# Edge positions beside the second round of values, and the order of GpSimd's work, in a two-layer graph transformer

## The diff under test

The 40 keys are handled in 10 groups of 4 and no longer in 4 groups of 10. The positions are computed between the evictions of the second round of values (`values`, d == 1), one group after each tile, and no longer between those of pair 1's queries and keys. The masks and counts move to the columns of each row block that the first three pairs do not fill. GpSimd makes 24 pieces ahead of slot 4's low half and 30 ahead of slot 5's, and begins to scatter after slot 5; before, it made 5 pieces and began to scatter ahead of slot 3's low half.

```diff
@@ -38,7 +38,7 @@
 NBK = 2 * NB
 NST = 118
 BW = HN + 1
-GK = 10
+GK = NBK // NT
 OUTS_AT = [5 * u // 2 + 1 for u in range(4 * NT)]
 assert NST * ST >= EDGES + NBK * (ST - 1) - ST + 1 and NST % 2 == 0 and NBK % GK == 0
 
@@ -168,9 +168,8 @@
         rec = SR(S1 + 22912, F32, ET, 2, parts=EP)
         pos = SR(S1 + 24192, U32, ET, parts=EP)
         minus = SR(S1 + 24832, F32, NST * ST * 2 // 128)
-        mask = R1(0, F16, NBK, ET, parts=EP)
-        cum = R1(12800, F16, NBK, ET, parts=EP)
-        spot = [R1(25600 + 6400 * j, F32, GK, ET, parts=EP) for j in range(2)]
+        mask, cum = ([R1(4096 * c + at, F16, GK, ET, parts=EP) for c in range(NT)] for at in (1536, 2816))
+        spot = [SR(S1 + 18432, F32, GK, ET, parts=EP)] + [R1(4096 * c + 1536, F32, GK, ET, parts=EP) for c in range(NT - 1)]
         ones, lower = SR(S1 + 26752, F32, 128), SR(S1 + 27264, F32, 128)
         small, key_ids = R2(10496, F32, 12, NBK, parts=EP), R2(12416, F32, NBK, parts=EP)
         smalli = R2(12576, I32, NBK, parts=EP)
@@ -811,11 +811,11 @@
 
         GB = (TILE0["mix1_out"] + 4 * NT) % 4
 
-        PIECE_END = {0: 0, 1: 5, 2: 12, 3: 21, 4: 28, 5: 38, 6: 52, 7: PIECES}
-        AFTER_SLOT = {5: 2, 6: 3, 8: 4, 9: 5, 11: 6}
-
-        def pieces_of(p):
-            return range(PIECE_END[p - 1], PIECE_END[p])
+        PIECES_TO = {2: 10, 3: 24, 4: 30, 5: 35, 6: 40, 8: 45, 9: 50, 11: 55, 12: PIECES}
+        EDGES_TO = {5: 24, 6: 48, 7: 62, 8: 86, 9: 110, 10: 124, 11: 148, 12: ET}
+
+        def upto_slot(table, n):
+            return range(max([0] + [e for k, e in table.items() if k < n]), table.get(n, 0))
 
         def soft_tiles(soft, p, T, b, s):
 
@@ -1450,22 +1450,16 @@
             def low_part(n):
                 pool.wait_ge(w_high, 2 * n - 2)
                 split_low(n % 2, 2048)
-            for n in range(2, 12):
+            for n in range(2, 13):
                 low_part(n)
-                if n == 2:
-                    for k in pieces_of(1):
-                        piece(k)
+                if n == 5:
                     pool.wait_ge(e_pos, 1)
                     pool.wait_ge(e_clear, 16)
-                for t in range((n - 2) * ET // 10, (n - 1) * ET // 10):
+                for t in upto_slot(EDGES_TO, n):
                     g.indirect_dma_start(edges_d, bass.IndirectOffsetOnAxis(pos[:, t:t + 1], 0),
                                          rec[:, t, :], None).then_inc(e_moved, 16)
-                if n in AFTER_SLOT:
-                    for k in pieces_of(AFTER_SLOT[n]):
-                        piece(k)
-            low_part(12)
-            for k in pieces_of(PAIRS - 1):
-                piece(k)
+                for k in upto_slot(PIECES_TO, n):
+                    piece(k)
             pool.wait_ge(b_loaded, 32)
 
             def scale(i):
@@ -1605,8 +1599,8 @@
                 sp.wait_ge(pw_split, p + 1)
                 sp.dma_start(moe_d[p // 8, :, at:at + PIECE], psh[p % 2]).then_inc(pw_saved[p % 2], 16)
                 sp.dma_start(moe_d[p // 8, :, at + 2048:at + 2048 + PIECE], psl[p % 2]).then_inc(pw_saved[p % 2], 16)
-            def save_pieces(p):
-                for k in pieces_of(p):
+            def save_pieces(n):
+                for k in upto_slot(PIECES_TO, n):
                     if k == PIECES - 8:
                         load_scale()
                     piece_save(k)
@@ -1630,15 +1624,10 @@
                 sp.dma_start(bc_d[:, NT * r:NT * r + NT, NODES:NP], zeros).then_inc(bc_saved, 16)
             for k in range(2):
                 piece_load(k)
-            for p in range(1, PAIRS):
-                if p == 1:
-                    save_pieces(p)
-                if p > 1 and (3 * p + 6) // 2 - (3 * p + 3) // 2 == 2:
-                    load_slot((3 * p + 4) // 2)
-                if p < PAIRS - 1:
-                    load_slot((3 * p + 6) // 2)
-                if p > 1:
-                    save_pieces(p)
+            for n in range(2, 13):
+                if 3 < n + 1 < 13:
+                    load_slot(n + 1)
+                save_pieces(n)
             for s in range(2):
                 sp.wait_ge(pw_saved[s], 16 * PIECES)
             load(sp, 13, wst[:, 0:2048], A["w_gnn0"][1])
@@ -1759,22 +1748,23 @@
                 stat(i)
 
             def mark(c):
-                v.tensor_tensor(mask[:, c * GK:(c + 1) * GK], keyf.unsqueeze(1).to_broadcast([EP, GK, ET]),
+                v.tensor_tensor(mask[c], keyf.unsqueeze(1).to_broadcast([EP, GK, ET]),
                                 key_ids[:, c * GK:(c + 1) * GK].unsqueeze(2).to_broadcast([EP, GK, ET]), ALU.is_equal
                                 ).then_inc(e_mask, 1)
 
             def count(c):
                 dve.wait_ge(e_mask, c + 1)
-                group = mask[:, c * GK:(c + 1) * GK].rearrange("p b t -> p (b t)")
-                ch.link(v.tensor_tensor_scan(cum[:, c * GK:(c + 1) * GK].rearrange("p b t -> p (b t)"),
-                                             group, group, 0.0, ALU.add, ALU.max))
+                group = mask[c].rearrange("p b t -> p (b t)")
+                ch.link(v.tensor_tensor_scan(cum[c].rearrange("p b t -> p (b t)"), group, group, 0.0, ALU.add, ALU.max))
+                v.tensor_copy(small[:, 1, c * GK:(c + 1) * GK], cum[c][:, :, ET - 1]).then_inc(e_ends, 1)
 
             def spots(c):
-                for b in range(c * GK, (c + 1) * GK):
-                    m = stt(spot[min(c, 1)][:, b - c * GK], cum[:, b], small[:, 8, b:b + 1], mask[:, b], ALU.add, ALU.mult)
+                for b in range(GK):
+                    at = c * GK + b
+                    m = stt(spot[c][:, b], cum[c][:, b], small[:, 8, at:at + 1], mask[c][:, b], ALU.add, ALU.mult)
                 ch.link(m)
                 if c > 0:
-                    ch.link(v.tensor_tensor(spot[0], spot[0], spot[1], ALU.add))
+                    ch.link(v.tensor_tensor(spot[0], spot[0], spot[c], ALU.add))
             for i in range(NT + 3):
                 if i < NT:
                     if i + 2 < NT:
@@ -1785,18 +1775,21 @@
                 if i == NT:
                     dve.wait_ge(const_ready, 1)
                 if i >= NT:
-                    mark(i - NT)
-            mark(3)
+                    for c in range(3 * (i - NT), 3 * (i - NT) + 3):
+                        mark(c)
+            mark(NT - 1)
             T0 += NT
-            for c in range(2):
+            for c in range(5):
                 count(c)
             qk0_dve_one(dve, 0, T0, 0)
-            count(2)
+            for c in range(5, 8):
+                count(c)
             qk0_dve_one(dve, 0, T0, 1)
-            count(3)
+            for c in range(8, NT):
+                count(c)
             qk0_dve_one(dve, 0, T0, 2)
+            dve.wait_ge(e_ends, NT)
             groups = [small[:, j].rearrange("p (a b) -> p a b", b=GK) for j in range(2)]
-            ch.link(v.tensor_copy(small[:, 1], cum[:, :, ET - 1]))
             ch.link(v.tensor_copy(groups[0][:, :, 0:1], groups[1][:, :, 0:1]))
             v.tensor_tensor(groups[0][:, :, 1:GK], groups[1][:, :, 1:GK], groups[1][:, :, 0:GK - 1],
                             ALU.subtract).then_inc(e_total, 1)
@@ -1821,17 +1814,16 @@
                 ch.link(v.tensor_scalar(small[:, 11, 0:1], small[:, 10, 0:1], float(NBK - 1), float(HP), ALU.min, ALU.mult))
                 v.tensor_copy(st_col, small[:, 11, 0:1]).then_inc(st_made, 1)
 
-            def place_edges(t):
-                if 1 <= t <= 4:
-                    spots(t - 1)
-                if t == 5:
+            def values(dve, d, T):
+                for i in range(NT):
+                    v0_dve_one(dve, d, T, i)
+                    if d == 1:
+                        spots(i)
+                if d == 1:
                     ch.link(v.tensor_reduce(posf, spot[0].rearrange("p b t -> p t b"), AX.X, ALU.add))
                     v.tensor_copy(pos, posf).then_inc(e_pos, 1)
                     supertiles()
-
-            def heads(dve, p, T):
-                qk0_dve(dve, p, T, place_edges if p == 1 else None)
-            mix0(dve, v0_dve, heads, attn_dve)
+            mix0(dve, values, qk0_dve, attn_dve)
             dve.wait_ge(fold_out, NGR)
             T0 = TILE0["gnn0"]
```

More of the change, by code:

```diff
@@ L320, in build_program @@
         e_sums = sem("e_sums")
+        e_ends = sem("e_ends")
         e_mask, st_made, st_moved = sem("e_mask"), sem("st_made"), sem("st_moved")
```

## The program it belongs to

```python
xn = layernorm(x)
qkv = xn @ W_qkv                       # 16 heads of 64
attn = relu(q @ k.T * 64 ** -0.5) @ v  # first attention, before its norm and output projection
...
# both graph convolutions sum messages over the edges (src, dst, edge_type)
out = segment_sum(msg, row)
...
# the expert weights W1, W2 are used at the very end
y = relu(xm @ W1) @ W2
```

## Baseline

| what | value |
|---|---|
| time, median of 3 runs | 2280.74 us (2280.06 to 2281.73) |
| the profiled execution's own time | 2280.91 us |
| its span in the trace | 2279.1 us |
| PE busy | 2091.0 us (92%) |
| DVE busy | 1233.8 us (54%) |
| POOL (GpSimd) busy | 1084.2 us (48%) |
| ACT busy | 745.9 us (33%) |
| PE's longest wait for an eviction of queries and keys (line 637) | 7.9 us |

### Its profile

How to read it: one execution, slowest core, us unless ns; L and a number is a source line. 1 busy time by engine, 2 the same in 40 slices (tenths; PEclk the granted TensorE clock), 3 DMA queues, 4 the chain that set the end, 5 groups by cost and what they waited for, 6 DMA issues and landing times.

```text
span 2279.1 us, 41575 instructions
## 1 busy us (share of the span) xinstructions
PE 2091.0 (92%) x16528; PEld 1439.8 (63%) x16528; DVE 1233.8 (54%) x2218; ACT 745.9 (33%) x1090; POOL 1084.2 (48%) x797
## 2 busy tenths in 40 slices
PE   5979999999999989969989989989999999976997
PEld 5536565565458867734545567747877888864665
DVE  5881554445568799965534622436445534285332
ACT  4243554445554444420130502211211222051332
POOL 5457778788855401025503862025224425422554
PEclk8989999999999999979999999989999999987999
DMA  3311332341454301060001021200100100376886
GB/s 136 82 34 39 85 76 48 85 112 44 125 142 129 120 30 38 2 205 19 19 0 49 24 72 36 85 28 29 56 28 28 46 1 29 117 295 198 150 154 110
DMA packets 106982, 176.89 MB, mean 78 GB/s; under 512 B 31057, under 2 KB 76248, under 8 KB 100542
## 3 DMA queue, kind: packets, MB, share of 16 engines
q1 hardware_dynamic: 89966, 145.63, 20.0%
q0 software_dynamic: 16848, 28.90, 7.4%
HBM read 120.82 MB, written 53.49 MB: 76 GB/s over the span
## 4 chain that ended last, share of the span: by engine, by line
PE 77%; DVE 10%; POOL 5%; issue 4%; ACT 2%; DMA 2%; DVEq 0%; POOLq 0%; ACTq 0%; SPq 0%
PE ps L481 18%; PE ps L483 18%; PE ps L484 18%; PE pt L691 5%; PE ps L675 3%; DVE RB L772 2%; PE pt L869 1%; DVE RB L1739 1%; PE ps L1114 1%; PE pt L675 1%; PE ps L1116 1%; PE ps L1115 1%; PE pt L1095 1%; POOL RB L1523 1%; PE ps L1146 1%
## 5 line engine op out<-in xcount | busy, mean ns | idle before, releaser
L481 PE MATMUL ps<-WR,RB 128*128 128x256 f16 (+2 forms) x2280 | 642.8, 282 | 17.1 <-DVE SR L1739 10.0
L483 PE MATMUL ps<-WR,RB 128*128 128x256 f16 (+2 forms) x2280 | 642.0, 282 | 0.0
L484 PE MATMUL ps<-WR,RB 128*128 128x256 f16 (+2 forms) x2280 | 641.7, 281 | 0.0
L481 PEld LDWEIGHTS ps<-WR,RB 128*128 128x128 f16 x2280 | 224.6, 99 | 66.1 <-issue 15.5
L481 PE MATMUL ps<-RB,WR 128*128 128x512 f16 (+1 forms) x720 | 245.2, 341 | 9.5 <-DVE RB L433 7.4
L484 PEld LDWEIGHTS ps<-WR,RB 128*128 128x128 f16 x2280 | 224.4, 98 | 44.2 <-issue 1.0
L483 PEld LDWEIGHTS ps<-WR,RB 128*128 128x128 f16 x2280 | 224.9, 99 | 42.2 <-issue 0.8
L1394 POOL TENSOR_TENSOR WR<-WR,units 128x3072 f32<-128x3072 f32 (+2 forms) x18 | 81.4, 4522 | 353.1 <-PE ps L481 348.1
L1401 POOL TENSOR_TENSOR WR<-WR 128x2048 f16<-128x2048 f32 (+2 forms) x40 | 189.0, 4724 | 125.6 <-ACT WR L588 124.0
L484 PE MATMUL ps<-RB,WR 128*128 128x512 f16 (+1 forms) x720 | 245.1, 340 | 0.0
L483 PE MATMUL ps<-RB,WR 128*128 128x512 f16 (+1 forms) x720 | 245.1, 340 | 0.0
(11 more groups left out here) (336 smaller groups left out, 4047.1 us busy)
## 6 DMA issues: line engine op xcount, KB each, us to landing
WR<-in_w_moe SPq DMA_DIRECT2D x64, 256.0 KB, 3.4
moe_split<-WR SPq DMA_DIRECT2D x128, 128.0 KB, 1.8
RB<-moe_split SPq DMA_DIRECT2D x8, 2048.0 KB, 13.4
WR<-in_w_mix SPq DMA_DIRECT2D x12, 1024.0 KB
WR<-in_w_mix SPq DMA_DIRECT2D x8, 1536.0 KB
RB<-in_x SPq DMA_DIRECT2D x18, 512.0 KB, 6.1
WR<-in_w_out SPq DMA_DIRECT2D x8, 1024.0 KB
RB<-counts SPq DMA_DIRECT2D x10, 640.0 KB, 4.7
```

The source lines that it names most:

```text
L481: m = nc.tensor.matmul(o, ah, bh, start=(k == 0), stop=False)
L483: nc.tensor.matmul(o, ah, bl, start=False, stop=False)
L484: m = nc.tensor.matmul(o, al, bh, start=False, stop=(k == n - 1))
```

## On the chip

Run time stayed within half a per cent, up by 0.45%.

| what | before | after |
|---|---|---|
| time, median of 10 and 9 runs | 2280.76 us (2279.12 to 2282.45) | 2289.61 us (2286.74 to 2296.42) |
| the profiled execution's own time | 2280.91 us | 2296.73 us |
| its span in the trace | 2279.1 us | 2294.9 us |
| VectorE busy | 1233.8 us | 1270.7 us |
| TensorE busy | 2091.0 us | 2097.1 us |

The kernel got slower: the ratio to before is 1.0045, with a 95% interval of 1.0033 to 1.0056. The runs also spread more, over 9.7 us where those of before spread over 3.3; three of the nine took 2286.7 to 2288.1 us, three 2293.6 to 2296.4. The profiled execution is slower than all of them, 7 us above the median, so a second trace of the same kernel is read further down.

A forecast was written before the change was run, and what follows sets the result against it. TensorE bounds this part, stopped by VectorE evictions or late weight splits; some 15 us freed are lost to slot 4, leaving 2280.7 + 5 = 2285.7 us. Predicted 2285 us, between 2276 and 2291.

The forecast's parts named there:

- The change frees some 15 us at pair 1: Attention of pair 0 follows pair 1's projections sooner; some 15 us freed, second values ending near 182 us instead of 197.02.
- What ends the gain is slot 4: Pair 2's weights, split near 201.5 us behind 24 pieces: TensorE begins pair 2 4 us late, perhaps 1 us more for clock.
- Four position operations and an addition take 4.5 us: Beside the second values (2.6 us a tile), VectorE falls behind, finishing near 205 us; four banks spare TensorE most waiting.
- The strongest way to the other side: Pieces at their bare 3.35 us, undelayed by loads, split slot 4 near 185 us: about 12 us gained, 2269 us.

## Review

### Why the prediction was right or wrong

The main cause: GpSimd now makes 24 weight pieces ahead of slot 4's split and beside the positions. That pays the gain back in two ways at once: slot 4 comes late for TensorE, and VectorE's position operations are slowed. The changed kernel was traced twice, in an execution of 2296.73 us and in one of 2287.74 us. The place where pair 2's last tile is evicted shows the loss, each figure from one trace:

| kernel | slot 4 split at | positions done at | pair 2's last tile | against before |
|---|---|---|---|---|
| before | 189.03 us | 133.2 us | 222.38 us | |
| positions moved, GpSimd resting beside them, slot 4 early | 169.77 | 190.8 | 207.83 | -14.5 us |
| the same, slot 4 late | 194.54 | 187.1 | 222.17 | -0.2 |
| slot 4 early, pieces beside the positions | 169.54 | 215.3 | 225.85 | +3.5 |
| the change, second trace | 199.04 | 216.6 | 227.22 | +4.8 |
| the change, first trace | 195.75 | 223.4 | 235.14 | +12.8 |

The late slot alone takes the whole gain: with GpSimd at rest beside the positions and the split at 194.54 us, 14.3 of 14.5 us are gone. In the second trace of the change the split ends at 199.04 us, TensorE waits for it (10.7 us) and for none of VectorE's evictions of pair 2, and the loss of 4.8 us is the slot's alone. In the first trace, the slot by itself would have brought pair 2's last tile to 223.2 us (its first tile came at 203.00 us, and the pair takes 20.2 us from there), 0.8 us late; the other 12 us are VectorE's. Its position operations read two operands from SBUF and take 379 ns in the median beside a resting GpSimd, 1194 ns beside pieces, so that it left pair 2's evictions until 224.01 us. By itself, with an early slot, this overlap takes 18.0 us and so the whole gain too (225.85 against 207.83 us). GpSimd's new order without the move of the positions shows the same price: the positions then ended at 153.3 us and not 133.2, and the kernel took 2300.99 us against 2281.73. The kernel took 2289.61 us against 2280.76; with neither late slot nor overlap it took 2273.57 us against 2281.73.

Point by point:

- "The change frees some 15 us at pair 1": right. 13.4 us came there, and 14.5 us at pair 2's last tile where nothing else was in the way; the second values then ended at 182.5 us, as forecast. The finer count costs 2.4 us of it: 10 groups of 4 keys brought pair 1's first tile from 95.89 to 98.33 us; with 4 groups of 10 and GpSimd's new order it stood at 95.20 us.
- "What ends the gain is slot 4, split near 201.5 us after 24 pieces; TensorE begins pair 2 4 us late, plus 1 us of clock, and that loss stays": the mechanism was right, and its size came out by luck. In the second trace pair 2 came 4.8 us late, close to the 5 forecast, but as the sum of two errors that cancel. The split ended at 195.75 and 199.04 us, so that it was 1.3 us early and 2.0 us late against the 197 us of before, not 4: the load of slot 4 held no piece up (the forecast gave it 3 us), and the first piece began at 94.34 and 95.55 us, not 96.59. The slower clock made the first tile 2.1 and 2.8 us longer, not 1.
- "Four position operations and an addition take 4.5 us; VectorE is done near 205 us and four banks keep TensorE from waiting for all of it" (it fills four tiles in turn): this step failed. The slowing had been seen (ten operations in 8.03 us beside pieces, in 3.04 us without), but only for these operations. The additions doubled as well (mostly 1.54 to 1.70 us in place of 0.83), a GpSimd split of 4 us held one operation for all its length (7.1 us for four), and in one trace the last cast too (3.81 us). A group and its addition took 4.9 to 6.2 us in the later part of the first trace, and 8.8 with a split, and VectorE was done at 216.6 and 223.4 us. Besides, ten groups at 4.5 us from 159.5 us on make 204.5: the ten evictions between them (0.34 us each) and the closing reduction and cast (1.5 us) were left out. With the end at 216.6 us only three tiles of pair 2, itself held up by its slot until 199 us, waited for VectorE, and TensorE waited for none of them; with the end at 223.4 us this added 12 us to the loss. The time of 2285 us had no term for it. The kernel was 8.9 us slower and not 4.3; as far as the traces show, this is the term that was missing. On another occasion 11 runs of the same kernel were only 3.4 us slower than before, about what was forecast, and in the one of them that was traced VectorE was done in time.
- The strongest way to the other side, slot 4 split near 185 us and 12 us gained, named the slot alone. With the slot at 169.5 us and the pieces beside the positions the kernel still took 2288.5 us; a resting GpSimd was needed as well.

The Trainium skill, "SBUF — State Buffer", section "SBUF: two separate sides", says that VectorE and GpSimd share one pair of SBUF ports, that a VectorE operation with two SBUF inputs contends with a GpSimd operation that reads SBUF, and that the loser "fully blocks" for the whole instruction. The traces agree: with one GpSimd split of 4.06 us and almost no transfer (4 GB/s) beside them, one position operation took 3601 ns, where the median is 379. The same page's section "Who interferes with whom" says that a VectorE operation with at most one SBUF input, outside certain modes, does not contend. The traces agree: the values' evictions, with one input in PSUM and one in SBUF, stayed at 423 to 425 ns beside the pieces.

What stays open: behind pair 2 the changed kernel lost another 3.0 and 2.0 us in its two traces. Both hold 3.4 us that went in the first feed-forward block, where the change touches nothing and where nearly every trace but that of the kernel before loses as much (see the last section). And the median of its runs was 8.9 us over before on one occasion and 3.4 us on another. The two traces show how far one execution can stand from another (7.9 us at pair 2's last tile), but what decides when VectorE falls that far behind wasn't settled, and the unprofiled runs can't show it.

### What to carry to other kernels

When work of one engine is moved beside another's, price it with that neighbour at work and not from the rows in which it rests: VectorE operations with both inputs in SBUF (here 379 ns) took three times as long beside GpSimd's elementwise work, and as long as a whole GpSimd operation where they met one of 4 us. VectorE's evictions out of PSUM were not slowed, so GpSimd's elementwise work belongs beside those. And where two delays run side by side, take both away before judging either: each alone hid a gain of 14.5 us at pair 2's last tile.

### What the runs showed of the hardware that was not expected

- A position operation that takes 379 ns took 4169 ns beside a GpSimd operation of 4.13 us, and a cast of 0.24 us took 3.81 us. GpSimd paid less: slot 4's split took 4.13 and 4.64 us in the two traces, against 4.06 us undisturbed.
- After a wait of 9.3 to 12.6 us for slot 4, TensorE's first tile of 24 matrix products of 512 columns took 7.5 to 8.0 us, not 5.2. So the clock adds 2 to 3 us to each such wait. The granted clock was 0.69 over the 8 us behind the wait of 9.3 us. The Trainium skill, "TensorE: Matmul & The Clock Gate", section "What's actually happening", gives two levels of 1.2 and 2.4 GHz, with the lower one for an idle array, and the trace agrees.
- The same short idling was followed by a lower clock in some traces and by none in others. In one stretch of the first feed-forward block TensorE was busy 7.54 of 10 us in both kernels, and was granted 1.00 before and 0.92 after (columns: the stretch, its length, the busy us of PE, PEld, DVE, ACT and POOL, the granted clock, the DMA share, GB/s):

```profile
1148.00:1158.00 10.00, 7.54 (x40) 3.80 (x38) 3.59 (x8) 3.43 (x3) 1.07 (x4) 1.00 0.00 0
```

```profile
1160.50:1170.50 10.00, 7.54 (x36) 3.60 (x34) 3.59 (x8) 3.44 (x3) 1.07 (x4) 0.92 0.00 0
```

The change touches nothing there. From ScalarE's start at 1154.77 us to its start at 1187.24 us, both times of the kernel before, 32.5 us passed in the trace of before and in one other (GpSimd at rest beside the positions, slot 4 split at 194.54 us). In the six remaining traces, both of the changed kernel among them, 35.7 to 35.8 us passed between the same two operations. So two executions can differ by 3.3 us in a stretch that no edit touches. With one trace of the kernel before it isn't known how often its unprofiled runs lose them too, and a comparison of single traces holds this much beside what the edit does.
